# Search counts summed on VectorE instead of TensorE in a fused transformer block, with another order of steps

## What was changed

The product with the block matrix of ones is gone. VectorE turns the counts of 128 partitions, repeated over 32 columns, by a transposition of 32x32 blocks, so that every partition holds the 32 counts of its group in a row, reduces that row and sets the next trial (`settle:r`). The fillers are steps of their own (`warm:r`), five of them. The list of steps has another order. Some waits directly behind a VectorE write are moved to the instruction that reads. In the last product, tiles 4 to 7 go through a "big" buffer, the shift `row_y1` times its share is added to xt before, and each tile is added and stored by itself. Two parts of the list are shown, from round 16 on before and from round 20 on after.

```diff
...
-    norm_stats:experts,1 values1:0 transpose:attn1,0 decide:16+ sign:16 norm:experts,1 scores1:0
-    transpose:experts,1 decide:17 shift1:0 scores1:1 sign:17 exp1:0 shift1:1 values1:1 pool_gate:1 gate:1
-    decide:18 sums1:0 exp1:1 scale1:0 exp_gate:1 sign:18 experts:4 experts:5 sums1:1 transpose_probs1:0
-    weigh_gate:1 scale1:1 decide:19 spread_gate:1 weigh_experts:4 experts:6 count:19 decide:20 add_experts:4
-    transpose_probs1:1 weigh_experts:5 sign:20 add_experts:5 experts:7 scores1:2 weigh_experts:6 decide:21+
-    weigh_experts:7 attend1:0 attend1:1 add_experts:6 sign:21 add_experts:7 shift1:2 decide:22 exp1:2 scores1:3
-    shift1:3 sign:22 values1:2 decide:23 norm_stats:attn1,1 sign:23 sums1:2 values1:3 scale1:2 decide:24+
-    sign:24 norm:attn1,1 exp1:3 decide:25+ sign:25 transpose:attn1,1 transpose_probs1:2 sums1:3 decide:26+
-    sign:26 scores1:4 scale1:3 transpose_probs1:3 decide:27+ attend1:2 sign:27 decide:28+ sign:28 decide:29+
-    sign:29 shift1:4 attend1:3 decide:30+ sign:30 decide:31+ limits exp1:4 sums1:4 perturb:w1 scale1:4 values1:4
-    values1:5 transpose_probs1:4 perturb:w2 fold_router values1:6 router_shift norm_stats:moe,0 norm:moe,0
...
+    keys1:13 sign:19 keys1:14 keys1:15 norm:attn1,0 values1:1 transpose:attn1,0 settle:20 norm:ffn0,1
+    norm_stats:experts,1 scores1:0 shift1:0 exp1:0 scores1:1 norm:experts,1 scores1:2 transpose:experts,1
+    shift1:1 sign:20 sums1:0 pool_gate:1 warm:9 warm:10 shift1:2 router_shift exp1:1 settle:21 exp1:2 warm:11
+    gate:1 scale1:0 exp_gate:1 sign:21 weigh_gate:1 sums1:1 experts:4 transpose_probs1:0 sums1:2 experts:5
+    scale1:1 settle:22 spread_gate:1 sign:22 transpose_probs1:1 scale1:2 scores1:3 weigh_experts:4 settle:23
+    add_experts:4 weigh_experts:5 sign:23 settle:24 transpose_probs1:2 shift1:3 attend1:0 experts:6 experts:7
+    weigh_experts:6 add_experts:5 exp1:3 count:24 sums1:3 attend1:1 weigh_experts:7 settle:25 values1:2
+    add_experts:6 values1:3 sign:25 attend1:2 scale1:3 add_experts:7 settle:26 norm_stats:attn1,1
+    transpose_probs1:3 sign:26 values1:4 settle:27 norm:attn1,1 sign:27 attend1:3 transpose:attn1,1
+    norm_stats:moe,0 settle:28 values1:5 sign:28 norm:moe,0 scores1:4 scores1:5 transpose:moe,0 warm:14 shift1:4
+    exp1:4 sums1:4 scores1:6 shift1:5 scale1:4 exp1:5 settle:29 up1:0,0,0 sums1:5 scale1:5 shift1:6 scores1:7
+    router:0 transpose_probs1:4 sign:29 up1:0,0,2 attend1:4 shift1:7 exp1:6 settle:30 transpose_probs1:5 sums1:6
+    exp1:7 sign:30 sums1:7 scale1:6 values1:6 scale1:7 attend1:5 values1:7 settle:31 exp_router:0 limits
+    transpose_probs1:6 transpose_probs1:7 perturb:w1 attend1:6 attend1:7 norm_stats:moe,1 weigh_router:0
+    norm:moe,1 up1:0,1,0 down1:0,0 transpose:moe,1 up1:0,1,2 up1:1,0,0 up1:1,0,2 perturb:w2 router:1 down1:0,1
+    exp_router:1 weigh_router:1 up1:1,1,0 up1:1,1,2 down1:1,0 down1:1,1
...
-        "down1": [("small", "dve")],
-        "decide": [("small", "dve")] if step == "decide" and n[0] >= 1 else [],
+        "down1": [("big", "dve")] * 2 if step == "down1" and n == (1, 1) else [("small", "dve")],
+        "warm": [("small", None)],
         "limits": [("small", "dve")],
...
         ones = sb("ones", [P, P])
-        groups = sb("groups", [P, P], F16)
...
         rank_below = sb("rank_below", [P, 1])
-        signs = sb("signs", [P, BITS], F16)
+        signs = sb("signs", [P, BITS])
+        found = sb("found", [P, BITS])
...
-            for g in range(HALVES):
-                sp.wait_ge(sem("x_done"), TH * (g + 1))
-                sp.dma_start(out_tok[:, half_tiles(g)], xt[:, half_tiles(g)]).then_inc(sem("stored"), 16)
-            sp.wait_ge(sem("stored"), 16 * HALVES)
+            sp.wait_ge(sem("x_done"), TH)
+            sp.dma_start(out_tok[:, 0:TH], xt[:, 0:TH]).then_inc(sem("stored"), 16)
+            for t in range(TH, TILES):
+                if t % 2 == 0:
+                    sp.wait_ge(sem("x_done"), TH + (t - TH) // 2 + 1)
+                else:
+                    wait_drained(sp, "down1", (HALVES - 1, 1), (t - TH) // 2)
+                sp.dma_start(out_tok[:, t:t + 1], xt[:, t:t + 1]).then_inc(sem("stored"), 16)
+            sp.wait_ge(sem("stored"), 16 * (1 + TH))
 
...
-                        wait_drained(act, "decide", n)
-                    with nc.allow_low_precision("sums of 2048 signs: whole numbers up to 2048, exact in float16"):
-                        nc.scalar.activation(below[:], searched(r), ACT.Sign, bias=trial[:, r:r + 1],
-                                             scale=-0.5 / bit_of(r),
-                                             accum_out=signs[:, r:r + 1]).then_inc(sem("signs_ready"), 1)
+                        wait_settled(act, r)
+                    nc.scalar.activation(below[:], searched(r), ACT.Sign, bias=trial[:, r:r + 1],
+                                         scale=-0.5 / bit_of(r),
...
+            x_written, x1_written, sum_read = [0] * TILES, [0] * HALVES, [0]
...
                     wait_loaded(dve, "x")
+                elif name == "x1":
+                    wait_drained(dve, "project0", (g,))
+                elif name == "ffn0":
+                    wait_drained(dve, "down0", (g,))
+                elif name == "moe":
+                    wait_drained(dve, "attend1", (tiles[-1],))
+                else:
+                    after(max(x_written[t] for t in tiles))
                 for t in tiles:
...
                     V.tensor_scalar(shrunk, shrunk, EPS, None, ALU.add).then_inc(sem("var_norm_ready"), 1)
-                wait_norm(dve, name, g)
-                after(m)
                 if name == "ffn0":
-                    after(step_done(V.tensor_tensor(xt[:, half], xt[:, half], x1[:, half], ALU.add)))
+                    wait_norm(dve, name, g)
+                    m = step_done(V.tensor_tensor(xt[:, half], xt[:, half], x1[:, half], ALU.add))
+                    for t in tiles:
+                        x_written[t] = m
 
...
                 after(step_done(V.tensor_scalar(below[:], top, high_part[:], 65536.0, ALU.subtract, ALU.mult)))
                 V.tensor_tensor(ranked_w[:], below[:], low, ALU.add).then_inc(sem("keys_ready"), 1)
 
-            def decide(r):
-
-                key = ("decide", (r,), 0)
+            def settle(r):
+
                 if r == 0:
...
                     magnitude(ranked_w[:], ranked_w[:]).then_inc(sem("keys_ready"), 1)
                     dve.wait_ge(sem("keys_ready"), 1)
                     return
                 dst = {HIGH_BITS: high_part[:], BITS: limit[:]}.get(r, trial[:, r:r + 1] if r < BITS else None)
-                wait_filled(dve, *key)
+                own = slice(r - 1, r)
+                if ("count", (r - 1,)) in todo:
+                    dve.wait_ge(sem("below_counted"), turn("count", r - 1))
+                    at_most = rank_below
+                else:
+                    dve.wait_ge(sem("signs_ready"), turn("sign", r - 1))
+                    at_most = rank
+                after(step_done(V.transpose(turned[:], signs[:, own].broadcast_to([P, 32]))))
+                after(step_done(V.tensor_reduce(found[:, own], turned[:], AX, ALU.add)))
                 dve.wait_ge(sem("doubled"), r)
-                at_most = rank_below if ("count", (r - 1,)) in todo else rank
-                drained(V.scalar_tensor_tensor(out=dst, in0=psum(key)[:, 0:1], scalar=at_most[:],
-                                               in1=doubled[:, r - 1:r], op0=ALU.is_le, op1=ALU.add))
+                V.scalar_tensor_tensor(out=dst, in0=found[:, own], scalar=at_most[:], in1=doubled[:, own],
+                                       op0=ALU.is_le, op1=ALU.add).then_inc(sem("settled"), 1)
                 if r == HIGH_BITS:
                     low_keys()
 
             def double(r):
                 if r not in (0, HIGH_BITS):
-                    wait_drained(dve, "decide", (r,))
+                    wait_settled(dve, r)
                 V.tensor_scalar(doubled[:, r:r + 1], trial[:, r:r + 1], 2.0, -0.5,
                 after(step_done(V.tensor_tensor(share[:, half, 1], share[:, half, 1], total[:, half], ALU.mult)))
+                if g == HALVES - 1:
+                    for t in range(g * TH, g * TH + TH):
+                        m = step_done(V.scalar_tensor_tensor(out=xt[:, t], in0=rows["row_y1"][:],
+                                                             scalar=share[:, t, 1:2], in1=xt[:, t],
+                                                             op0=ALU.mult, op1=ALU.add))
+                    after(m)
 
...
                     wait_filled(dve, *key)
+                    wait_norm(dve, "attn0", n[0])
                     drained(V.tensor_tensor(res[:, half], psum(key)[:].rearrange("p (t d) -> p t d", t=TH),
                                             xn[:, half], ALU.add))
-                    wait_drained(dve, *key)
                 elif step == "bias_x1":
 
                     half = half_tiles(n[0])
```

(127 more changed lines are left out.)

## What the kernel has to compute

```python
x = x + _L0_xattn_ref(_layernorm(x), ctx, ctx, mask, ...)   # 16 heads of 8, Wo, layer norm, gelu FFN of 512, layer norm
x = x + _L0_ffn_ref(_layernorm(x), ...)                     # 8 experts, gates from the mean over 64 tokens, top 2
x = x + _L1_xattn_ref(_layernorm(x), ctx, ctx, fside, ...)  # 16 heads of 64, additive mask
x = x + _L1_ffn_ref(_layernorm(x), ...)                     # router over a clean and 7 equal perturbed experts
```

```python
def _perturb_attractive(w, scale=0.8, sparsity=0.1):
    a = jnp.abs(w)
    flat = a.ravel()
    n = flat.shape[0]
    k = max(1, int(n * sparsity / 2))
    s = jnp.sort(flat)
    thr_bot = s[k - 1]
    thr_top = s[n - k]
    tier = jnp.where(a >= thr_top, -1.0, jnp.where(a <= thr_bot, 1.0, 0.0))
    return w + scale * w * tier
```

## Baseline

| | us |
|---|---|
| median of 3 runs | 274.27 |
| lowest and highest | 269.01, 275.01 |
| the profiled execution's own time | 271.99 |
| its span in the profile | 270.3 |
| TensorE busy | 238.6 (88%) |
| VectorE busy | 183.2 (68%) |
| ScalarE busy | 181.1 (67%) |
| GpSimd busy | 102.5 (38%) |

### One profiled run, no edit

How to read it: one execution, slowest core, us unless ns; L and a number is a source line. 1 busy time by engine, 2 the same in 40 slices (tenths; PEclk the granted TensorE clock), 3 DMA queues, 4 the chain that set the end, 5 groups by cost and what they waited for, 6 DMA issues and landing times.

```text
span 270.3 us, 4330 instructions
## 1 busy us (share of the span) xinstructions
PE 238.6 (88%) x1575; PEld 135.4 (50%) x1575; DVE 183.2 (68%) x500; ACT 181.1 (67%) x200; POOL 102.5 (38%) x74
## 2 busy tenths in 40 slices
PE   8579959989999879999999799978759999998992
PEld 3364635663465645456333346335423445667582
DVE  3775688838968864898987867954259595915333
ACT  1437775776998595786869866898746329970650
POOL 2264920641721218643026797424102154342000
PEclk9959986999999997999999889999999999999999
DMA  6999500000000000000000000000000000000101
GB/s 176 282 238 196 135 0 2 2 0 0 1 5 0 2 0 2 0 1 1 0 2 0 0 0 2 0 1 2 0 0 4 0 0 2 0 2 1 39 2 39
DMA packets 12907, 7.72 MB, mean 29 GB/s; under 512 B 3003, under 2 KB 12246, under 8 KB 12758
## 3 DMA queue, kind: packets, MB, share of 16 engines
q1 hardware_dynamic: 12886, 7.44, 11.1%
HBM read 6.91 MB, written 0.52 MB: 27 GB/s over the span
## 4 chain that ended last, share of the span: by engine, by line
PE 29%; ACT 9%; DVE 8%; issue 4%; POOL 1%; DVEq 0%
PE big L1344 5%; PE big L1298 5%; ACT below L605 5%; PE small L1309 4%; PE small L1248 4%; PE big L1195 3%; PE big L1093 2%; ACT wide L513 2%; PE big L1282 2%; DVE xn L698 2%; ACT work L523 1%; POOL rstd L473 1%; DVE stats L680 1%; PE small L1100 1%; DVE expert_sum L1012 1%
## 5 line engine op out<-in xcount | busy, mean ns | idle before, releaser
L605 ACT ACTIVATE below<-ranked_w,trial 128x2048 bf16<-128x2048 f32 (+1 forms) x28 | 56.0, 1999 | 10.4 <-DVE trial L775 10.4
L491 POOL TENSOR_TENSOR work<-work,row_max 128x1024 f32<-128x1024 f32 x16 | 30.4, 1903 | 43.4 <-DVE row_max L732 43.4
L473 POOL TENSOR_TENSOR rstd<-var_eps,half_exp 128x4 f32<-128x4 f32 x12 | 12.5, 1040 | 58.3 <-DVE var_eps L685 58.2
L1256 PE MATMUL big<-ctx_T,qk_w 128*128 128x512 f32 x64 | 32.2, 637 | 0.0
L1298 PE MATMUL big<-vo_w,ctx_T 128*64 128x512 f32 x128 | 28.9, 595 | 0.0
L513 ACT ACTIVATE keys<-big 128x1024 f32<-128x1024 f32 x17 | 17.2, 1019 | 11.7 <-PE big L1256 9.5
L506 POOL TENSOR_TENSOR work<-work,row_inv 128x1024 f32<-128x1024 f32 x8 | 15.2, 1910 | 23.8 <-DVE row_inv L1019 23.8
L513 ACT ACTIVATE wide<-big 128x1024 f32<-128x1024 f32 x16 | 15.8, 1019 | 9.8 <-PE big L1298 4.9
L523 ACT ACTIVATE work<-work 128x1024 f32<-128x1024 f32 x16 | 16.8, 1052 | 8.1 <-POOL work L491 8.1
L732 DVE TENSOR_REDUCE row_max<-work 128x16 f32<-128x1024 f32 x16 | 19.5, 1220 | 0.5
L498 POOL TENSOR_TENSOR work<-work,gates 128x1024 f32<-128x1024 f32 x8 | 15.6, 1947 | 11.0 <-DVE gates L895 6.7
(11 more groups left out here) (209 smaller groups left out, 452.6 us busy)
## 6 DMA issues: line engine op xcount, KB each, us to landing
ranked_w<-in_L_ffn_W_dram SPq DMA_DIRECT2D x4, 256.0 KB, 7.2
ctx_tok<-in_ctx_dram SPq DMA_DIRECT2D x1, 512.0 KB, 4.2
xt<-in_x_dram SPq DMA_DIRECT2D x1, 512.0 KB, 5.5
raw<-in_L_xattn_Wo_dram SPq DMA_DIRECT2D x1, 512.0 KB, 4.3
raw<-in_L_xattn_Wq_dram SPq DMA_DIRECT2D x1, 512.0 KB, 5.2
raw<-in_L_xattn_Wk_dram SPq DMA_DIRECT2D x1, 512.0 KB, 8.0
w<-in_L_xattn_W_dram SPq DMA_DIRECT2D x2, 256.0 KB, 8.1
expert_w<-in_L_ffn_expert_w_dram SPq DMA_DIRECT2D x1, 512.0 KB, 9.2
```

The source lines that it names most:

```text
L491: nc.gpsimd.tensor_tensor(buf, buf, by_head(row_max[:, t]), ALU.subtract).then_inc(sem(f"shifted{step[-1]}"), 1)
L605: nc.scalar.activation(below[:], searched(r), ACT.Sign, bias=trial[:, r:r + 1], scale=-0.5 / bit_of(r), accum_out=signs[:, r:r + 1]).then_ ...
L1256: ins = nc.tensor.matmul(ps[:, g], qk_w[:, n[0]], ctx_T[:, g * TC:g * TC + TC], start=True, stop=True)
```

## Forecast, written ahead of the run

TensorE was taken to bound most of the kernel, except the search stretch from 167 to 200 us. From 274.3 us, minus about half of 13, minus 4, minus 2.5, plus 2 gave 263 us, between 254 and 272.

## Timing with the edit

The kernel now needs 10.4% less time.

The changed kernel takes 241.69 us in the median of 4 runs (241.59 to 243.42), against 272.75 us before (269.01 to 275.01). The ratio is 0.896, with a 95% interval of 0.887 to 0.906. The prediction was 263 us, at the lowest 254.

The account below looks back on a forecast made before the run.

Parts of the forecast that it names:

- The step that failed: Search stretch, 167 to 200 us: reordered real work fills TensorE's 7 us idle and the filler time; minus 4 us.
- TensorE's idle time directly before the counting products: Where TensorE is the limit: counting products waiting for sign counts stop holding back later products; no size given.
- The step on TensorE's work: Whole kernel: fewer fillers and no counting products save TensorE some 13 us, about half of it counted as gain.
- The step on longer rounds: Search's 31 rounds: transposition and reduction take 0.3 to 0.4 us against 0.17; some 5 us, mostly hidden, plus 2 counted.
- The step on the end: Behind the last product: the addition and all but one of four tile updates leave the path, about 1.5 us.
- The moved waits: Over the norms: waits moved from behind VectorE writes may give 1 us.
- The strongest way to the other side: Search: rounds in VectorE's fixed order delay it, perturbed products wait, and few fillers let TensorE's clock fall; about 276 us.

## Afterwards

### Why the kernel became faster, and the prediction fell short

**The main cause.** The kernel went from 272.75 to 241.69 us because two halves of the change work together: VectorE's sum takes the 31-round search out of TensorE's order, and the new order puts work of the second attention and the last layer beside the search. With the two lists tried here, neither half helps without the other. The four combinations, as ratios to the kernel before (the moved waits and single stores are in all but the first; in the new order two steps are moved, without which the kernel with the product would wait for ever):

| | product on TensorE | sum on VectorE |
|---|---|---|
| old order | 1.00 (the kernel before) | 1.028 (278.3 us) |
| new order (two steps moved) | 1.047 (284.3 us) | 0.903 (245.1 us) |

Each half alone makes the kernel slower, and together they make it faster by 39 us than the new order with the product. An order made for the product, with the late work moved ahead in it, was not tried, so it is not shown that the gain needs VectorE's sum in every order. With the counting product left in the new order, TensorE stood idle for 22.5 us in ten products that waited for ScalarE's sign count, for 5.0 us in another behind VectorE, and the search ended near 245 us, against 206 us with VectorE's sum in the same order. In the changed kernel TensorE has no instruction in the search until its very end, so what stands behind a round in the list does not wait for that round on TensorE.

**Where the time went.** The search ends 3.5 us later than before, but 37.6 us follow it instead of 71.5 us. With only that part of the order undone (34 steps of the second attention and of the last layer put back behind the search), the kernel took 264.4 us, 22.7 us more than the changed kernel: 14.5 us of it are idle time of TensorE (9.3 us in one wait for the end of the search), and 8.2 us the longer time of the same matmuls, at a mean clock of 0.948 against 0.986. The way from the kernel before in three steps: VectorE's sum in the old order costs 8 us, the new list without its late part gives 13.9 us, and the late part 22.7 us. The 13.9 us hold seven fillers fewer and much reordering, and were not taken apart.

**The step that failed.** The prediction gave the better filled search stretch 4 us, because TensorE idled only 7 us in the 33 us before the search's end, and part of the rest was fillers. The 22.7 us stand against this term. It asked how much idle time there was in the last 33 us before the search's end; ahead of that end TensorE idled 23.8 us in all. It should have asked how much work stood behind the search that did not need its result; the list of steps shows that: tiles 4 to 7 of the second attention, and the router and the clean expert of the last layer for the first half of the tokens. Such work need not fit into the last 33 us: moved ahead, it takes up idle time and the room of removed fillers all along the search, and the steps behind the search have less to wait for. The prediction also added its terms up as if each stood alone, and the table shows that the two main parts have opposite signs alone and together. TensorE's idle time directly before the counting products, 9.1 us in the trace before, was named in the prediction as something that would go, but no term of the sum was put on it.

**The step on TensorE's work.** The 13 us of fillers and counting products saved were forecast as 13 and measured as 11.3 (13.2 + 5.3 less 7.2), since the five fillers, put at 5.5 us, took 7.2: one of their instructions lasted 830 ns in the mean, against 643 ns before. Half of them were counted as gain. TensorE saved another 7.9 us in products that did not change; these were nowhere in the forecast, and the granted clock rose from 0.962 to 0.986 meanwhile. The changed kernel's own 1,530 matmuls, in two other orders, took 224.6 us at 0.965 and 227.6 us at 0.948, against 219.4 us, so the clock is part of it.

**The step on longer rounds.** Forecast: 0.3 to 0.4 us for the transposition and the reduction in place of 0.17 us, 2 us on the path. A transposition took 0.20 us and a reduction 0.19 us. Where rounds follow each other directly, one takes 2.85 us with VectorE's sum and took 2.62 us with the product, as forecast. In the old order this and what comes with it cost 8 us rather than 2: the search ended near 205 us instead of 199, and the clock's mean was 0.938 to 0.950, against 0.968 to 0.981 in the kernel before run beside it. The cost was not one slow instruction: with the round's last instruction cut from 604 to 273 ns the time stayed at 277.6 us. The twelve fillers of that list also stood elsewhere in time: before, a filler was part of the step that waited for a sign count. How the 8 us divide between the longer rounds, their place behind other work in VectorE's order, the fillers and the lower clock stays open.

**The step on the end.** Forecast 1.5 us; the time from the last product to the end went from at least 4.6 to 2.3 us. The moved waits were given 1 us and were not tried apart.

**The strongest way to the other side** was that rounds in VectorE's fixed order would delay the search, and the clock would fall. Both were seen when the order was kept (278.3 us). In the new order the search is late by 3.5 us and it does not matter, because what waits for it is small: the limits and two perturbations. TensorE has 9 us of other products between the search's end and the first one that reads a perturbed weight, near 211.4 us; that weight is ready near 209.3 us, and TensorE waits for no other engine in that stretch.

### What to carry to other kernels

A long serial chain with a tiny step on the bottleneck engine costs that engine little time and much freedom: 31 products of 0.17 us take 5.3 us, but in the new order TensorE stood idle before them for 28.4 us, since everything behind each of them waited with it. Before moving such a step, count the work that needs not wait for the chain's result, all of it, and not the idle time next to the chain. And a change that removes a coupling and one that uses the freedom should be measured together: apart, both were slower here.

### What the runs showed of the hardware

An instruction of VectorE on 128 values took up to seven times its usual time here. The one that sets the next trial read one operand from PSUM before and never took over 220 ns. Now it reads two tensors from SBUF, and its 27 common instances go from 219 to 1,525 ns, 447 in the mean. In the traces of the changed kernel and of VectorE's sum in the old order, each of them that took over 240 ns lies beside a GpSimd instruction on 128x512 or 128x1024 elements that reads SBUF, and ends within 0.03 us of it. In the kernel with VectorE's sum in the old order (timeline: start us, us):

```profile
192.34 1.90 POOL L495 TENSOR_TENSOR work<-work,row_max 128x1024 f32<-128x1024 f32 x1 [5.36 <-DVE row_max L743]
192.64 1.62 DVE L792 SCALAR_TENSOR_TENSOR trial<-found,rank,doubled 128x1 f32<-128x1 f32 x1
```

GpSimd's instruction ends at 194.24 us and VectorE's at 194.26. The same step with one SBUF tensor and two scalars of a partition took 272 to 276 ns every time. The Trainium skill, page "SBUF — State Buffer", section "SBUF: two separate sides", says that the port pair shared by VectorE and GpSimd is a lock held for a whole instruction, and counts a VectorE instruction with two SBUF inputs among those that need it against a GpSimd instruction that reads SBUF. By that rule a short instruction waits out a long one, and for GpSimd's large instructions both traces agree, with 1.62 us here. Its small ones did not hold VectorE up: five of the short instructions lie wholly beside GpSimd's instruction on 128x4 elements, which takes 1.0 us and has two SBUF inputs, and took 0.22 us. In the changed kernel:

```profile
84.94 1.01 POOL L478 TENSOR_TENSOR rstd<-var_eps,half_exp 128x4 f32<-128x4 f32 x1 [6.21 <-DVE var_eps L696]
85.60 0.22 DVE L793 SCALAR_TENSOR_TENSOR trial<-found,rank,doubled 128x1 f32<-128x1 f32 x1
```

So a lock for the whole of any GpSimd instruction is not what these rows show; why the small ones are different stays open. The transpositions and the reductions, with one input each, stayed between 152 and 213 and between 185 and 189 ns, beside the same GpSimd work.

TensorE's granted clock fell to one half, 1.2 GHz of its two levels 1.2 and 2.4 GHz, near 134 us, behind 4 us in which TensorE had worked for 1.1 us. With three fillers in what followed, TensorE was busy for 4.0 us of the next stretch from 136 to 140 us, and the clock was back near 141 us; without them it was busy for 0.96 us there and the clock was back near 145 us. The two times follow from the mean clock of the stretch from 140 to 146 us, 0.92 and 0.59. So the fillers did not keep the clock from falling; they brought it back some 4 us earlier.
